# Decay segments by resident per-step matrices, share steps in late slots, shared-expert units spread between routing ranks

### What does this kernel compute?

```python
# x (4, 512, 256); mod: six vectors per batch from silu(c) @ Wmod
h = layernorm(x) * (1 + ca) + sa
x = x + ga * mamba2(h)               # 64 heads of 64, state 128, chunks of 32 steps
h = layernorm(x) * (1 + cb) + sb
x = x + gb * moe(h)                  # 64 experts of 176, top 6, and a shared expert of 352

# in mamba2, for each chunk of 32 steps and each head
At    = -exp(A_log) * softplus(dt + dt_bias)
A_cum = cumsum(At)
L_tri = exp(segsum(At))              # 0 above the diagonal
Yd    = (C B^T * L_tri) @ (x dt)
decay = exp(A_cum[-1] - A_cum)
Yoff  = C @ (B decay, x dt) * exp(A_cum)
y     = Yd + Yoff + D x
# then y * silu(gate), RMS norm, output projection
```

### What does the change do?

The segment exponents of step `l` of all heads are now the product of a constant 128x128 matrix for that step (stationary, loaded from memory) with `at` (256 columns, one for each head and tile). A step has two such matrices (for the in-chunk sum and for the sum over the whole chunk), each multiplied with `at_hi` and `at_lo`; both results lie in one bank, ScalarE takes one exponential of it, and VectorE masks the first half by a column of `upto` and adds the second into `el`, whose elements of one step lie 32 apart. Banks and exponentials form a ring of eight. The 32 matrices of a batch stay in two halves of 2.1 MB, which share memory with other tiles and are loaded again for each batch on GpSimd's queue.

The share steps of batch `c` go from slots 0 and 1 two batches on (for batch 2, of the final stage) to slots 25 to 31 of batch `c + 1`. The shared units get new places, and the gap grows from 27 to 29 steps. The modulation is computed in two parts, of which the first two of six vectors come first, and the second convolved projection of batch 0 comes earlier. Loops of the DMA queue are unrolled. Filler matmuls among the experts go from two a tile to eight after every eighth tile.

```diff
-GAP = 27
-SHARED_AT = (4, 6, 7, 8, 9, 10, 11, 13, 14, 18, 20, 22)
+SHARE_AT = 25
+SEGMENTS_AT = 28
+GAP = 29
+SHARED_AT = (5, 7, 10, 13, 17, 20, 23, 24, 25, 26, 27, 28)
...
+def segment_constants():
+
+    k = np.arange(P)
+    same = (k[:, None] // CHUNK) == (k[None, :] // CHUNK)
+    later = same & (k[:, None] > k[None, :])
+    upto = ((k[:, None] % CHUNK) <= np.arange(CHUNK))[:, :, None]
+    w = np.stack([later[:, None, :] & upto, (same[:, None, :] & upto) * 1.0 + later[:, None, :]], 2)
+    return w.astype(np.float32).reshape(P, 2, HALF, 2, P).transpose(1, 0, 2, 3, 4)
...
+            def segment(b, u):
+
+                n = b * CHUNK + u
+                step = seg_step(b, u)
+                half, at_ = divmod(step, HALF)
+                if u in (0, HALF):
+                    pe.wait_ge(S["seg_wb" if half else "seg_wa"], 16 * (b + 1))
+                if u >= RING:
+                    pe.wait_ge(S["seg_exp"], n - RING + 1)
+                w = (seg_wb if half else seg_wa)[:, at_, :, :]
+                for which in range(2):
+                    o = seg_bank(u)[:, which * TH:(which + 1) * TH]
+                    mm(o, w[:, which, :], at_hi[:, :, :, :].rearrange("p j t h -> p (j t h)"), start=True, stop=False)
+                    i = mm(o, w[:, which, :], at_lo[:, :, :, :].rearrange("p j t h -> p (j t h)"), start=False, stop=True)
+                i.then_inc(S["seg_mm"], 1)
...
-                fill(2)
+                if i % 8 == 7:
+                    fill(8)
...
+                act.wait_ge(S["seg_mm"], n + 1)
+                f(ebuf[:, u % RING, :], seg_bank(u)[:, :], ACT.Exp).then_inc(S["seg_exp"], 1)
...
+            def segment(b, u):
+
+                dve.wait_ge(S["seg_exp"], b * CHUNK + u + 1)
+                step = seg_step(b, u)
+                e = ebuf[:, u % RING, :]
+                out = el[:, :, :, :, step].rearrange("p j t h -> p (j t h)")
+                v.scalar_tensor_tensor(out, e[:, 0:TH], upto[:, step:step + 1], e[:, TH:2 * TH], ALU.mult, ALU.add)\
+                    .then_inc(S["seg_done"], 1)
...
-                if c and j < 2:
-                    share(c - 1, 3 * j, 3 * j + 3)
+                if b < BATCH and SHARE_AT <= j <= SHARE_AT + TOP_K:
+                    if j == SHARE_AT:
+                        dve.wait_ge(S["attn_res"], (c + 1) * KE)
+                    share(c, j - SHARE_AT - 1, j - SHARE_AT)
...
+            def load_segments(b, half):
+
+                if half:
+                    for t in range(HD):
+                        pool.wait_ge(S[f"sent{t}"], 16 * TOP_K * max(0, b - 1))
+                    g_.dma_start(seg_wb[:, :, :, :], seg_const[1]).then_inc(S["seg_wb"], 16)
+                else:
...
+                    g_.dma_start(seg_wa[:, :, :, :], seg_const[0]).then_inc(S["seg_wa"], 16)
...
+                    if j == SEGMENTS_AT and b + 1 < BATCH:
+                        load_segments(b + 1, 0)
+                if b + 1 < BATCH:
+                    load_segments(b + 1, 1)
```

More of the change, by code:

```diff
@@ L28 @@
 CPT = P // CHUNK
[L29 to L32, removed]
+TH = TILES * HEADS
+HALF = CHUNK // 2
+RING = 8
+SEG_BANKS = (6, 0, 1, 2, 3, 7, 4, 5)
 IN_COLS = 2 * KE * P
@@ L71, in constants @@
     same = (k[:, None] // CHUNK) == (k[None, :] // CHUNK)
-    ident = np.eye(P)
+    upto = (k[:, None] % CHUNK) <= np.arange(CHUNK)
+    return np.concatenate([np.eye(P), np.ones((P, P)), same, upto], 1).astype(np.float32)
+def segment_constants():
+    k = np.arange(P)
+    same = (k[:, None] // CHUNK) == (k[None, :] // CHUNK)
     later = same & (k[:, None] > k[None, :])
-    upto = (k[:, None] % CHUNK) <= np.arange(CHUNK)
-    return np.concatenate([ident, later, same, upto, (upto - 1.0) * 1e30, np.ones((P, P))], 1).astype(np.float32)
+    upto = ((k[:, None] % CHUNK) <= np.arange(CHUNK))[:, :, None]
+    w = np.stack([later[:, None, :] & upto, (same[:, None, :] & upto) * 1.0 + later[:, None, :]], 2)
+    return w.astype(np.float32).reshape(P, 2, HALF, 2, P).transpose(1, 0, 2, 3, 4)
 def routing_constants():
@@ L106, in sb @@
             return on.enter_context(nc.sbuf_tensor(name, shape, dt))
-        CONSTS = 4 * P + 2 * CHUNK
-        consts = sb("consts", [P, CONSTS])
-        ident, later, same = (consts[:, i * P:(i + 1) * P] for i in range(3))
+        consts = sb("consts", [P, 3 * P + CHUNK])
+        ident, ones, same = (consts[:, i * P:(i + 1) * P] for i in range(3))
         upto = consts[:, 3 * P:3 * P + CHUNK]
[L112 to L116, removed]
+        consts_r = sb("consts_r", [P, 2 * P], F32R)
+        ident_r, ones_r = (consts_r[:, i * P:(i + 1) * P] for i in range(2))
         x_all = sb("x_all", [P, KE, TOKENS])
@@ L174, in program @@
         share6 = sb("share6", [P, GTILES, TOP_K])
+        with ExitStack() as early:
+            seg_wb = sb("seg_wb", [P, HALF, 2, P], F32R, on=early)
         with ExitStack() as after:
@@ L239, in program @@
             gmask = sb("gmask", [P, TILES, 2, P], on=part)
-            e1 = sb("e1", [P, 2, SEG_UNIT], on=part)
-            e2 = sb("e2", [P, 2, SEG_UNIT], on=part)
+            ebuf = sb("e", [P, RING, SEQ], on=part)
             el = sb("el", [P, PAIRS, TILES, 2, CHUNK], on=part)
+            with ExitStack() as first:
+                cvec = sb("cvec", [P, KE, BATCH], on=first)
+                cact = sb("cact", [P, KE, BATCH], on=first)
+                gneg = sb("gneg", [P, 2, KE, BATCH], on=first)
+                gsign = sb("gsign", [P, 2, KE, BATCH], on=first)
+                gmag = sb("gmag", [P, 2, KE, BATCH], on=first)
+                modw = sb("modw", [P, KE, 6 * EMB], on=first)
+                gatew = sb("gatew", [P, KE, EXPERTS], on=first)
+                bcw = sb("bcw", [P, 2, KE, P], on=first)
+                dtw = sb("dtw", [P, KE, P], on=first)
+                alog = sb("alog", [P, HEADS], on=first)
+                aexp = sb("aexp", [P, HEADS], on=first)
             wi = sb("wi", [P, 2, IN_COLS], on=part)
@@ L252, in program @@
             ssq = sb("ssq", [P, SEQ], on=part)
-            acc, xf, gs, y = (a[:, n, :].rearrange("p (q n) -> p q n", q=2) for a, n in
-                              ((e1, 0), (e1, 1), (e2, 0), (e2, 1)))
+            acc, xf, gs, y = (ebuf[:, 2 * n:2 * n + 2, :] for n in range(4))
             zero = sb("zero", [P, 1], on=part)
@@ L267, in program, with seg_bank, seg_step @@
         p_x, p_first, p_row = bank[0:2], bank[2:4], bank[4:6]
-        def seg_bank(n, which):
-            return bank[4 * n + which]
+        def seg_bank(u):
+            return bank[SEG_BANKS[u % RING]]
+        def seg_step(b, u):
+            return (u + HALF) % CHUNK if b == 0 else u
         def dt_bank(b, turned):
@@ L330, in _ @@
         def _(sp):
-            for dst, src in ((consts[:, :], const), (x_all[:, :, tokens(0)], x_t[:, :, tokens(0)])):
+            for dst, src in ((x_all[:, :, tokens(0)], x_t[:, :, tokens(0)]), (consts[:, :], const)):
                 sp.dma_start(dst, src).then_inc(S["first_in"], 16)
-            for dst, src in ((cvec[:, :, :], c_t), (modw[:, :, :], mod_w)):
+            FIRST = 2 * EMB
+            for dst, src in ((cvec[:, :, :], c_t), (modw[:, :, 0:FIRST], mod_w[:, :, 0:FIRST])):
                 sp.dma_start(dst, src).then_inc(S["mod_in"], 16)
@@ L358, in _ @@
             sp.wait_ge(S["aneg_done"], 1)
-            with sp.Fori(0, BATCH) as b:
+            for b in range(BATCH):
                 for par in range(2):
                     load_in(b, par, par)
[L363 to L368, removed]
+                for j in range(PAIRS):
+                    if j + 2 < PAIRS:
+                        load_in(b, j + 2, j % 2)
+                    load_out(b, j, j % 2)
             sp.wait_ge(S["out_mm"], START["out_mm"] + BATCH * PAIRS)
@@ L628, in _, with modulation @@
             pe.wait_ge(S["silu_c"], 1)
[L629 to L633, removed]
+            def modulation(first, last):
+                for n in range(first, last):
+                    for k in range(KE):
+                        i = mm(bank[3][:, n * BATCH:(n + 1) * BATCH], modw[:, k, n * P:(n + 1) * P], cact[:, k, :],
+                               start=k == 0, stop=k == KE - 1)
+                i.then_inc(S["mod_mm"], 1)
@@ L657, in _ @@
[L657 to L663, removed]
+                pe.wait_ge(S["bc_taps"], 2 * (TAPS - 1) * (b + 1) if b else 0)
@@ new lines, in _ @@
+                pe.wait_ge(S["h_copied"], TILES * max(0, b - 1))
+                pe.wait_ge(S["mod_chain"], 10)
+                for u in range(CHUNK):
+                    if u == 1:
+                        pe.wait_ge(S["taps"], START["taps"] + (TAPS - 1) * g)
+                        pe.wait_ge(S["silu_g"], START["silu_g"] + g)
+                        pe.wait_ge(S["xt_done"], START["xt_done"] + g)
+                        pe.wait_ge(S["y_skip"], START["y_skip"] + g)
+                    if u == 5:
+                        if b:
+                            square_sums(b - 1)
```

(90 more changed lines are left out.)

122 lines of the change are left out of this document (43 added, 79 removed).

### What does the profiler show before the change?

One profiled execution on the slowest core, in us unless ns is written; L12 is line 12 of the kernel. 1 busy time (PEld: TensorE's weight loads), 2 busy tenths in 40 slices (PEclk: granted clock), 3 DMA queues, 4 the chain that ended last, 5 costly groups with the idle time before them and its releaser, 6 DMA issues. The chain is left out here.

```text
span 1737.0 us, 29842 instructions
## 1 busy us (share of the span) xinstructions
PE 1492.1 (86%) x9504; PEld 1136.9 (65%) x9504; DVE 1347.0 (78%) x2154; ACT 975.6 (56%) x1732; POOL 738.9 (43%) x578
## 2 busy tenths in 40 slices
PE   5789999889999769999887999969179999999921
PEld 4566666566766546666565677647169999999910
DVE  2669889678899578888759889954359999999966
ACT  3456766457566445656353556624148878778700
POOL 0434334543437733335843343820525555445510
PEclk6899999999999989999998999989689999999965
DMA  3011121011113111122201222310979989988754
GB/s 127 1 55 55 55 64 50 16 55 55 56 55 104 43 34 49 55 61 74 95 19 37 64 56 64 102 41 1 250 225 289 291 275 292 290 286 277 225 181 157
DMA packets 111089, 198.99 MB, mean 115 GB/s; under 512 B 17481, under 2 KB 63063, under 8 KB 110816
## 3 DMA queue, kind: packets, MB, share of 16 engines
q1 hardware_dynamic: 94048, 167.49, 31.3%
q0 software_dynamic: 12288, 25.41, 4.1%
q10 hardware_dynamic: 4608, 4.26, 0.9%
HBM read 160.96 MB, written 44.50 MB: 118 GB/s over the span
## 5 line engine op out<-in xcount | busy, mean ns | idle before, releaser
L1499 POOL TENSOR_TENSOR ssq<-ssq,ysq 128x512 f32<-128x512 f32 x128 | 165.6, 1293 | 448.7 <-ACT ysq L930 448.1
L1114 DVE SCALAR_TENSOR_TENSOR e<-bank,scal,e 128x511 f32<-128x511 f32 (+2 forms) x384 | 286.4, 746 | 27.8 <-ACT e L925 18.7
L1572 POOL DMA_INDIRECT outputs<-hsw,x_rows x160 | 190.5, 1190 | 216.6 <-DVE hsw L1444 207.1
L437 PE MATMUL bank<-h_hi,wi_hi 128*128 128x512 f32 x512 | 246.8, 482 | 18.5 <-issue 14.4
L620 PE MATMUL bank<-e,wn 128*128 128x512 f32 x512 | 256.9, 625 | 1.0 <-DVE e L1179 1.0
L925 ACT ACTIVATE e<-bank,scal 128x512 f32<-128x512 f32 x128 | 99.6, 778 | 200.2 <-PE bank L439 200.2
L439 PE MATMUL bank<-h_hi,wi_lo 128*128 128x512 f32 x512 | 206.4, 403 | 0.0
L438 PE MATMUL bank<-h_lo,wi_hi 128*128 128x512 f32 x512 | 205.4, 401 | 0.0
L1049 DVE TENSOR_TENSOR ew_lo<-ew,ew_hi 128x864 fp32r<-128x864 f32 x160 | 169.3, 1058 | 46.1 <-ACT ew_hi L809 36.4
L1486 POOL TENSOR_TENSOR wi_lo<-wi,wi_hi 128x512 fp32r<-128x512 f32 x128 | 165.9, 1296 | 48.9 <-ACT wi_hi L809 48.9
L809 ACT ACTIVATE ew_hi<-ew 128x864 fp32r<-128x864 f32 x160 | 145.7, 911 | 49.9 <-DMA ew<-expert_w 49.9
(11 more groups left out here) (239 smaller groups left out, 3617.1 us busy)
## 6 DMA issues: line engine op xcount, KB each, us to landing
ew<-expert_w SPq DMA_DIRECT2D x160, 432.0 KB, 4.3
wi<-in_w SPq DMA_DIRECT2D x128, 256.0 KB, 2.7
x_rows<-grouped SPq DMA_DIRECT2D x160, 130.0 KB, 3.2
wo<-out_w SPq DMA_DIRECT2D x128, 128.0 KB, 2.3
got<-outputs SPq DMA_DIRECT2D x16, 768.0 KB, 4.3
grouped<-zeros_out SPq DMA_DIRECT2D x33, 130.0 KB
grouped<-zeros_out ACTq DMA_DIRECT2D x32, 130.0 KB
outputs<-hsw,x_rows POOLq DMA_INDIRECT x160, 4.9
```

The lines of the kernel that those rows point to most:

```text
L437: mm(out, w_hi, x_hi, start=first, stop=False)
L1114: v.scalar_tensor_tensor(dst[:, d:], src[:, 0:SEQ - d], taps(TAPS - 1 - d), dst[:, d:], ALU.mult, ALU.add).then_inc(S[done], 1)
L1499: g_.tensor_tensor(ssq[:, :], ssq[:, :], ysq[:, :], ALU.add).then_inc(S["ssq_done"], 1)
L1572: g_.indirect_dma_start(outputs, bass.IndirectOffsetOnAxis(x_rows[:, i % XD, EMB:EMB + 1].bitcast(U32), 0), y_rows[:, i % YD, :], None, bo ...
```

### How fast was the old version?

| | |
|---|---|
| time, median of 3 runs | 1748.65 us (1747.83 to 1749.74) |
| profiled execution | 1739.2 us, its span 1737.0 us |
| busy share of the span: TensorE, VectorE, ScalarE, GpSimd | 86%, 78%, 56%, 43% |
| mean granted TensorE clock | 0.927 |
| segment stage and set-up of batch 0 | 0 to 95 us |
| end of the last output projection | 1135 us |

### Did it help?

Run time went down by 6.1%.

| | kernel before | kernel after |
|---|---|---|
| median of four runs each, us | 1749.2 | 1642.47 |
| lowest to highest, us | 1747.83 to 1750.15 | 1640.97 to 1644.69 |
| span of the profiled execution, us | 1737.0 | 1641.2 |

The ratio is 0.9391 (95% interval 0.9375 to 0.9408): the kernel is 6.1% faster.

A forecast was written before the change was run, and what follows sets the result against it. It took the segment stage as waiting on GpSimd's operand, itself waiting for VectorE, with no engine full, and the expert stage as bound by TensorE. Terms: 52 + 22 + 12 + 8 = 94 us, giving 1655 us, range 1615 to 1695.

The forecast's parts named there:

- Segments: Decay-segment stage heading each batch: 32 steps of 0.53 us, 17 us instead of 32; 13 us a batch after transfers, 52 us.
- The 2 us charged a batch: Segment stage: cost of two new 2.1 MB transfers a batch, the second issued only when the batch ends.
- The way to slower: Segment stage: output written 32 elements apart makes a step 1.8 us, each batch loses 26 us, about 1818 us; slower 0.04.
- Start and share steps: Set-up and attention batches: the earlier start and the moved share steps together gain perhaps 8 us.
- Units behind the rank step: Between attention and experts: six shared units ahead instead of eleven, about 20 us of matmuls moved behind, 12 us gained.
- Fillers: Expert tiles: halving filler matmuls takes a tile from 2.36 to 2.22 us, 22 us over 160 tiles.

### Why was the prediction right in its total and wrong in its terms?

The forecast was 1655 us, in a range of 1615 to 1695, and 1642.47 us were measured: direction and range held, with 94 us forecast and 106.7 gained (median 1749.2 us before). The main cause is the new segment stage: with segments and start changed alone the kernel ran 67.6 us faster than before. That the total came so near was in part luck: two terms were too small by some 15 and 31 us, two too large by some 15 and 9, and about 6 us were lost to a step that the forecast did not count.

**Segments: 52 us forecast, about 67 measured.** By the traces that is 18.5 us in batch 0 and 48.8 us over the three later batches (64.6 us gained there, less 15.8 for the share steps); with the segments and start changed alone it is 17.7 and 49.9. The mechanism was right. The old stage went at the pace of its moving operands (a unit every 4.0 us, with waits for GpSimd's product). The new one needs no such products, and its 32 steps took 16.22 us in batch 0, 0.507 us each where 0.53 was forecast. The size was right partly by luck: it had been worked out from ScalarE's exponential, which comes every 0.49 us there, while VectorE's write into `el`, which never idles, sets the pace. The step that missed was counting the gain from the first unit on. That part went from 37.1 to 24.5 us, the forecast 13. Ahead of it TensorE had waited for the first moving operand, 5.87 us in batch 0 and 3.2 to 5.8 us in the next three; with that wait gone, the time from the start of the last output matmuls to the first segment matmul went from 6.9 to 3.1 us in batch 1, 3.8 us more. The 2 us charged a batch for the late second half of the constants were not spent that way: there is no wait where the steps reach it. A wait of 3.16 us for VectorE's mean square, early in the stage, took their place.

**The way to slower did not happen.** It was that the segment output, written 32 elements apart, makes a step 1.8 us. (Its sum let the rest earn 35 us; the forecast's own other terms make 42, or 34 less the four charges of 2 us.) The strided operation takes 0.681 us for 256 elements a partition, where one of the same kind in the share steps, with 256 elements written side by side, takes 0.42 us, and steps follow each other at 0.507 us. The Trainium skill, "SBUF — State Buffer", section on the DMA port swizzle, says that SBUF is accessed in lines of 16 bytes and that each access crossing to a new line pays; these elements lie 128 bytes apart, and the trace agrees in direction (0.68 against 0.42 us), but no run here changed the stride alone.

**Start and share steps: 8 us forecast, about 39 measured.** The start gave up to 9.6 us: the last input of batch 0's segments was written at 43.6 instead of 53.3 us, though at 48.1 in the trace with segments and start changed alone. The share steps (VectorE's working out of the weights of a token's chosen experts) were the mis-sized term: putting them back to the head of the batches and of the final stage cost 29.4 us, or 27.5 by the ratios to the kernel before timed beside each. They were counted as VectorE work that moves, but they stood ahead of what TensorE needed first in a batch. With them back, VectorE spent 6.2 us on them before slot 0's product, TensorE waited 5.68 and 4.55 us, and the matmuls after each wait ran slow (1.97 and 1.70 us instead of 1.09, at a granted clock of 0.50 behind the first). In the late slots they still cost some 3 us a batch (212.15 us for batch 1, 208.75 without), much less than at its head. Half of the gain, 14.2 us, lies behind the last slot, where the last but one batch's share steps had stood ahead of the routing: with them there, the row numbers for the zeroing came 96.9 us behind the last slot instead of 84.4. The forecast had nothing for that.

**Units behind the rank step: 12 us forecast, none gained.** With the old places put back the kernel took 1639.48 us, 3.0 us less, with intervals that overlap. The forecast moved some 20 us of matmuls behind the rank step, which numbers the rows of the last batch and so releases sends and zeroing, and took 12 us of it as gained. The failed step was that matmuls taken out from ahead of the rank step bring it, and what it releases, forward by most of their time. Counted from the last slot, the rank step's matmul came 7.5 us earlier (69.6 us against 77.1), and it waited for VectorE's routing operations in both kernels (2.75 and 2.62 us). The row numbers of the sends came 5.6 us earlier, and those of the zeroing only 2.6, as VectorE now does its part of another unit ahead of them. And ScalarE, which issues half of the zeroing behind its last unit, began that 31 us later and ended it 7.5 us later. By the traces the first expert tile came 5.0 us earlier with the old places.

**Fillers: 22 us forecast, 13.2 measured.** The failed step took the busy times of VectorE (2.15 us a tile) and of the transfers for a floor, and expected the bursts to hide below it. Tiles between bursts took 2.02 us, so 2.15 was no floor: VectorE's four operations of a tile, 2.30 us by their durations, overlap at their ends, and the first of them starts 1.97 us after that of the last tile when all follow without a gap. But a burst of eight fillers added all of its 1.82 us, and the tile came to 2.25 us there, 2.28 over all. With the fillers as before and the segments new, the tiles took 375.2 us, so the gain is the fillers' own. With the same number of fillers spread one to a tile, the kernel ran 11.3 us faster still (1631.14 us).

**A step that the forecast left out.** With the segments and start changed alone, 6.2 us were lost between the last slot and the experts. The change also puts VectorE's split of the shared expert's weights behind the last attention sums, so that TensorE's first shared unit waited 5.54 us for it where it had waited 0.16, and started 29.7 us behind the last slot instead of 25.1; the row numbers for the zeroing were 7.1 us late before any zeroing began, so the slow zeroing of the last section is not the cause. The same wait stands in the kernel after.

**What stays open.** The single measurements add up (67.6 + 29.4 + 13.2 - 3.0 = 107.2 us, against 106.7), and so does the stretch from the last slot to the experts, which gained only 1.6 us: 14.2 from the share steps, less 5.9 for the unit places and 6.2 for the late split, make 2.1. The parts of this stretch are read from one execution each, and no run put the split alone back. Nor did a run take the segments apart from the earlier start and the unrolled loops of the DMA queue; how much of the 67.6 us is theirs is read from the trace of that run, where the segment stage holds 17.7 us in batch 0 and the slots with the later segment stages 49.9.

### What carries over to other kernels?

When a stage goes at the pace of products made for TensorE, putting the constant on the stationary side and the data on the moving side removes the products, and also the wait for the first of them, which a count of units misses. Cheap vector work belongs where TensorE has a slot's matmuls still ahead of it: at the head of a batch, or in the chain that leads to the sends, it costs its own time and slower matmuls behind it. Filler matmuls cost least singly, where they fill time in which TensorE would wait; in a burst each adds its full time. An engine's busy sum over a stretch is no floor for its pace where operations overlap at their ends. And a step brought forward on one engine gains only what the queues behind it let through: count what stands in order between it and what it releases.

### What was not expected of the hardware?

During the last back-to-back sends from GpSimd (indirect transfers, one every 1.27 us) the instructions of SyncE and ScalarE that issue transfers crawled, in every trace in which such transfers were issued then, but for the first one of the kernel before. Windows from that first trace (columns as in the other windows: busy time of TensorE matmuls, weight loads, VectorE, ScalarE and GpSimd, then clock, DMA share and GB/s), and register moves of SyncE between its issues by the tile's view (ns):

```profile
1228.00:1248.00 20.00, 0.53 (x2) 0.13 (x1) 9.54 (x24) 0.00 (x0) 15.43 (x16) 0.50 1.10 298
...
L396 SPq MOVE grouped<-zeros_out x32: 29/29/37, 1222.5 to 1256.2; - x32
```

The same two of the same kernel, second execution:

```profile
1228.00:1248.00 20.00, 0.00 (x0) 0.00 (x0) 5.88 (x14) 0.00 (x0) 14.97 (x15) 0.50 0.42 148
...
L396 SPq MOVE grouped<-zeros_out x32: 6/29/727, 1218.5 to 1270.5; - x32
```

A move between registers took 29 ns in the middle and up to 727 ns, the zeroing moved 148 GB/s instead of 298, and it lasted 52 us instead of 34. The stretch from the last slot to the first expert tile took 165.9 us instead of 152.1, more than the 10 us by which the two spans differ. In the kernel after, SyncE's half took 47 us in the same way. With SyncE's zeroing held back until the shared units were done, by which time the sends were over, it ran in 28 us, yet during the sends ScalarE had waited 11.56 and 8.72 us, the first time for a matmul that by the trace had ended 11.1 us earlier, and the total did not change. So the zeroing traffic is not the cause of these waits. Whether they and the slow register moves are one thing is not shown; their cause was not found, nor why one execution escaped the slow moves. Comparing that one with the traces after would have charged this stretch with a loss that the change did not make.
